# Nearest-node search of a graph layer: scores folded to the best of four nodes instead of the best of two

### Which function is being tuned?

```python
z = _lap_mul(A, x) @ W1 + b1
z = jax.nn.leaky_relu(z, negative_slope=0.1)
sq = jnp.sum(z * z, axis=-1)
d2 = sq[:, None] + sq[None, :] - 2.0 * (z @ z.T)
d2 = jnp.maximum(d2, 0.0)
S = jnp.exp(-jnp.sqrt(d2 + 1e-10) / (2.0 * sigma))
order = jnp.argsort(-S, axis=-1)
ranks = jnp.argsort(order, axis=-1)
S = jnp.where(ranks < k, S, 0.0)
out = _lap_mul(S + A, x) @ W2 + b2
x = _layernorm(x + out, axis=-1, eps=1e-05)
```

### What does the change do?

A score row is folded to the best of four nodes that lie 1024 apart, in place, into a row of 2048. ScalarE starts each of the two halves of the row with a copy of chunk 0 or 4, and VectorE folds chunks 1 to 3 and 5 to 7 into it, 1024 wide, from PSUM. A row of z_dram now holds four nodes, so four gathers bring 16 candidates, and the difference and the squares go over 16 of them. The squares of block b-2 come after the second copy of block b on ScalarE. Buffers for the candidates and the mapping from place to node are changed to match. The core of the diff:

```diff
+            def begin_fours(b, q, g):
+                act.wait_ge(scores_done, b * NS + (4 * g + 1))
+                if g == 0:
+                    act.wait_ge(row_free, b + 1)
+                act.activation(rows[q][:, g, :], ps[:, 0:2, :].rearrange("p c i -> p (c i)"), ACT.Copy
+                               ).then_inc(begun, 1)
             def square_diff(b, q):
                 act.wait_ge(diff_done, b + 1)
-                for c in range(2 * TOPK):
+                for c in range(4 * TOPK):
                     ins = act.activation(zg[q][:, c, :], zg[q][:, c, :], ACT.Square, accum_out=cand[q][:, c:c + 1])
                 ins.then_inc(diff_squared, 1)
...
-            with act.Fori(1, NB // 2) as g:
+            with act.Fori(1, NB // 2) as h:
                 for q in range(2):
-                    for cc in range(NS):
-                        keep_odd(g * 2 + q, cc)
-                        if cc == 5:
-                            square_diff(g * 2 + (q - 2), q)
+                    for g in range(2):
+                        begin_fours(h * 2 + q, q, g)
+                    square_diff(h * 2 + (q - 2), q)
...
             def fold(b, q, chunks):
                 for cc in chunks:
-                    dve.wait_ge(odd_ready, b * NS + (cc + 1))
-                    if cc == 0:
-                        dve.wait_ge(row_free, b + 1)
-                    even = ps[:, 2 * (cc % 4):2 * (cc % 4) + 2, :].rearrange("p c (n t) -> p (c n) t", t=2)[:, :, 0]
-                    dve.tensor_tensor(rows[q][:, cc * CH:(cc + 1) * CH], even, odd[:, cc % 4, :], ALU.max
-                                      ).then_inc(folded, 1)
+                    g, t = divmod(cc, 4)
+                    if t == 1:
+                        dve.wait_ge(begun, b * 2 + (g + 2))
+                    else:
+                        dve.wait_ge(folded, b * 6 + (3 + cc - g - 1))
+                    dve.wait_ge(scores_done, b * NS + (cc + 1))
+                    dve.tensor_tensor(rows[q][:, g, :], ps[:, 2 * t:2 * t + 2, :].rearrange("p c i -> p (c i)"),
+                                      rows[q][:, g, :], ALU.max).then_inc(folded, 1)
...
             def search(b, q):
-                fold(b, q, (0,))
                 best(b - 1, 1 - q)
-                fold(b, q, (1, 2, 3, 4))
+                fold(b, q, (1, 2))
                 find(b - 1, 1 - q)
-                fold(b, q, (5,))
+                fold(b, q, (3,))
                 negate(b - 2, q)
                 keep_pairs(b - 1, 1 - q)
                 order(b - 2)
+                fold(b, q, (5,))
+                place(b - 2)
                 fold(b, q, (6,))
-                place(b - 2)
+                keep_nearest(b - 2)
                 fold(b, q, (7,))
-                keep_nearest(b - 2)
...
             def difference(b, q, n):
                 pool.wait_ge(zg_sem[q], n * (16 * TOPK))
                 pool.wait_ge(zi_sem[q], n * 16)
-                pool.tensor_tensor(zg[q], zg[q], zi[:, q:q + 1, :].to_broadcast([P, 2 * TOPK, D]), ALU.subtract
+                pool.tensor_tensor(zg[q], zg[q], zi[:, q:q + 1, :].to_broadcast([P, 4 * TOPK, D]), ALU.subtract
                                    ).then_inc(diff_done, 1)
```

More of the change, by code:

```diff
@@ L37 @@
 HP = P // 2
-HSB = SB // 2
 CH = 512
@@ L131, in gnn_kernel @@
         rsum = sb("rsum", [P, SB])
+        part_at = -(-nc.sbuf_base // 32) * 32
         part = sb("part", [P, 2, SB])
@@ L152, in gnn_kernel @@
         stat = sb("stat", [P, 4, BS])
-        ncand = sb("ncand", [P, 2 * TOPK])
+        cands = sb("cands", [P, 2, 4 * TOPK])
+        ncand = sb("ncand", [P, 4 * TOPK])
         sums = nc.alloc_sbuf_tensor_at("sums", [P, 4, SB], F32, offset=sqp_at)
@@ L168, in gnn_kernel @@
         quarter_part = nc.alloc_sbuf_tensor_at("quarter_part", [P, 4 * RING + 1, 2, SB], F32R, offset=ring_at)
-        RAW2, HI2, LO2 = (4, 5, 6, 7, 8), (0, 1, 2, 3), (9, 10, 11)
+        RAW2, HI2, LO2 = (4, 5, 6, 7, 8), (0, 1, 2, 3), (10, 11, 9)
         y_parts = nc.alloc_sbuf_tensor_at("y_parts", [P, 2, 2, BS, D], F32R, offset=Y_at)
@@ L180, in gnn_kernel @@
         zst = nc.alloc_sbuf_tensor_at("zst", [P, 2, 2, P], F32R, offset=rsum_at)
-        odd = ystage2.rearrange("p a h b d -> p (a h) (b d)")
-        rows = [ring[:, 2, 4 * q:4 * q + 4, :].rearrange("p b i -> p (b i)") for q in range(2)]
+        rows = [ring[:, 2, 2 * q:2 * q + 2, :] for q in range(2)]
+        fours = [v.rearrange("p b i -> p (b i)") for v in rows]
         zi = ztmp[:, 0:2 * D].rearrange("p (q d) -> p q d", q=2)
-        zg = [part[:, 1, :], diag.rearrange("p b i -> p (b i)")]
-        zg = [v.rearrange("p (c d) -> p c d", d=D) for v in zg]
-        cand, best8 = [stat[:, 0, :], stat[:, 1, :]], stat[:, 2, :]
+        zg = [ystage2.rearrange("p a h b d -> p (a h b) d"),
+              nc.alloc_sbuf_tensor_at("zg1", [P, 2 * BS, D], F32, offset=part_at + SB * 4)[:, :, :]]
+        cand, best8 = [cands[:, q, :] for q in range(2)], stat[:, 2, :]
         slot8 = stat[:, 3, :].bitcast(U32)
@@ L257, in gnn_kernel @@
         f_step = sem("f_step")
-        odd_ready = sem("odd_ready")
+        begun = sem("begun")
         map_step = sem("map_step")
@@ L352, in plain, with nodes_of @@
             engine.sem_inc(passed, 1)
+        def nodes_of(f):
+            g, t = divmod(f, 4)
+            return z_dram[g * SB:(g + 1) * SB, t * D:(t + 1) * D].rearrange("(b p) d -> p b d", p=P)
         x_rows = x.rearrange("(i b p) d -> i p b d", b=BS, p=P)
@@ L422, in _ @@
             sp.wait_ge(z_step, Z_OPS * NS)
[L423 to L434, removed]
+            for b in range(NB):
+                if b > 1:
+                    sp.wait_ge(diff_done, b - 1)
+                sp.dma_start(zi[:, b % 2, :], nodes_of(b // BS)[:, b % BS, :]).then_inc(zi_sem[b % 2], 16)
             for v in range(4, 8):
@@ L616, in _ @@
                     turn_z(f - 1)
+            pe.wait_ge(zt_kept, NS)
+            pe.wait_ge(part_kept, 3 * NS)
             with pe.Fori(0, NB // 4) as g:
@@ L624, in _ @@
                         pe.wait_ge(part_kept, 3 * (cc + 1))
-                        pe.wait_ge(folded, g * (4 * NS) + (NS * q + cc + 1))
+                        if cc % 4:
+                            pe.wait_ge(folded, g * 24 + (6 * q + cc - cc // 4))
+                        else:
+                            pe.wait_ge(begun, g * 8 + (2 * q + cc // 4 + 1))
                         for c in range(2):
@@ L642, in turn @@
                 mm.then_inc(turned, 1)
-            pe.wait_ge(folded, 4 + NS * NB)
+            pe.wait_ge(folded, 3 + 6 * NB)
             pe.wait_ge(x_back, 16)
@@ L743, in store_z @@
                 act.wait_ge(zt_kept, f + 1)
-                act.dma_start(z_dram[f * HSB:(f + 1) * HSB, :].rearrange(
-                    "(b p) (t d) -> (p t) b d", p=HP, t=2), z_rows).then_inc(z_stored, 16)
+                act.dma_start(nodes_of(f), z_rows).then_inc(z_stored, 16)
             def first_of_z(f):
@@ L764, in _ @@
                         first_of_z(f - 3)
[L766 to L770, removed]
+            def begin_fours(b, q, g):
[4 more added lines that the diff above has]
+                               ).then_inc(begun, 1)
             def square_diff(b, q):
                 act.wait_ge(diff_done, b + 1)
-                for c in range(2 * TOPK):
+                for c in range(4 * TOPK):
                     ins = act.activation(zg[q][:, c, :], zg[q][:, c, :], ACT.Square, accum_out=cand[q][:, c:c + 1])
                 ins.then_inc(diff_squared, 1)
+            act.sem_inc(begun, 1)
             for b in range(2):
-                for cc in range(NS):
-                    keep_odd(b, cc)
-            with act.Fori(1, NB // 2) as g:
+                for g in range(2):
+                    begin_fours(b, b, g)
+            with act.Fori(1, NB // 2) as h:
                 for q in range(2):
-                    for cc in range(NS):
-                        keep_odd(g * 2 + q, cc)
-                        if cc == 5:
-                            square_diff(g * 2 + (q - 2), q)
+                    for g in range(2):
+                        begin_fours(h * 2 + q, q, g)
+                    square_diff(h * 2 + (q - 2), q)
             act.wait_ge(scores_done, NB * NS)
@@ L1009, in _ @@
             dve.wait_ge(zt_kept, NS)
-            dve.sem_inc(folded, 4)
+            dve.sem_inc(folded, 3)
             def fold(b, q, chunks):
                 for cc in chunks:
-                    dve.wait_ge(odd_ready, b * NS + (cc + 1))
-                    if cc == 0:
-                        dve.wait_ge(row_free, b + 1)
-                    even = ps[:, 2 * (cc % 4):2 * (cc % 4) + 2, :].rearrange("p c (n t) -> p (c n) t", t=2)[:, :, 0]
-                    dve.tensor_tensor(rows[q][:, cc * CH:(cc + 1) * CH], even, odd[:, cc % 4, :], ALU.max
-                                      ).then_inc(folded, 1)
+                    g, t = divmod(cc, 4)
+                    if t == 1:
```

(37 more changed lines are left out.)

### Where does the old version spend its time?

How to read it: one execution, slowest core, us unless ns; L and a number is a source line. 1 busy time by engine, 2 the same in 40 slices (tenths; PEclk the granted TensorE clock), 3 DMA queues, 4 the chain that set the end, 5 groups by cost and what they waited for, 6 DMA issues and landing times.

```text
span 2889.8 us, 32987 instructions
## 1 busy us (share of the span) xinstructions
PE 2601.1 (90%) x10210; PEld 1737.3 (60%) x10210; DVE 2415.8 (84%) x2156; ACT 1504.9 (52%) x2764; POOL 1129.6 (39%) x751
## 2 busy tenths in 40 slices
PE   2579899998999587999999999999869999999997
PEld 2234344455667464666666666666558778787786
DVE  6556656568899583999999999999968999999998
ACT  1333232235455473444444444444457778887786
POOL 0000000000000000444444444444449888898986
PEclk7799999999999798999999999999979999999999
DMA  9999999999999873111111111111179999999996
GB/s 403 422 422 421 421 421 421 418 374 403 396 380 330 245 263 134 41 40 41 39 39 38 40 41 41 40 41 41 64 245 396 372 384 406 403 409 383 383 406 261
DMA packets 165324, 756.38 MB, mean 262 GB/s; under 512 B 28529, under 2 KB 69618, under 8 KB 82930
## 3 DMA queue, kind: packets, MB, share of 16 engines
q1 hardware_dynamic: 136434, 700.66, 61.4%
q0 software_dynamic: 20480, 50.36, 5.5%
q10 hardware_dynamic: 8320, 4.19, 0.5%
HBM read 742.52 MB, written 12.62 MB: 261 GB/s over the span
## 4 chain that ended last, share of the span: by engine, by line
PE 54%; DMA 21%; DVE 9%; issue 6%; POOL 6%; ACT 4%; SPq 0%; ACTq 0%; POOLq 0%; DVEq 0%
PE ps L629 24%; DMA quarter<-at 10%; DMA quarter<-an 9%; PE ps L631 8%; PE ps L502 7%; PE ps L524 7%; PE ps L548 5%; DVE quarter_part L1103 4%; POOL diag L1289 3%; POOL ystage L1289 2%; ACT quarter_part L795 1%; DVE U L1178 1%; DMA z_dram<-part 1%; DVE part L885 1%; DMA d_dram<-dn 1%
## 5 line engine op out<-in xcount | busy, mean ns | idle before, releaser
L629 PE MATMUL ps<-z_hi,zst 128*128 128x512 f32 x2048 | 878.4, 487 | 2.5 <-DVEq L1010 2.5
L548 PE MATMUL ps<-quarter_part,q_hi 128*128 128x512 f32 x2048 | 640.1, 394 | 27.0 <-DVE quarter_part L1103 21.1
L1103 DVE TENSOR_TENSOR quarter_part<-quarter,quarter_part 128x2048 fp32r<-128x2048 f32 x256 | 598.7, 2378 | 42.5 <-ACT quarter_part L795 30.7
L502 PE MATMUL ps<-quarter,Y 128*128 128x512 f32 x1216 | 544.9, 610 | 44.4 <-DMA quarter<-at 40.8
L769 ACT ACTIVATE ystage<-ps 128x512 f32<-128x512 f32 x512 | 304.6, 595 | 505.6 <-PE ps L631 469.4
L795 ACT ACTIVATE quarter_part<-quarter 128x2048 fp32r<-128x2048 f32 x256 | 489.3, 1918 | 137.9 <-DMA quarter<-at 101.5
L548 PEld LDWEIGHTS ps<-quarter_part,q_hi 128*128 128x128 f32 x2048 | 385.6, 190 | 116.6 <-issue 27.0
L502 PEld LDWEIGHTS ps<-quarter,Y 128*128 128x128 f32 x1216 | 236.7, 196 | 345.2 <-issue 339.0
L629 PEld LDWEIGHTS ps<-z_hi,zst 128*128 128x128 f32 x2048 | 398.6, 195 | 49.1 <-DVEq L1010 3.4
L629 PE MATMUL ps<-z_lo,zst 128*128 128x512 f32 x1024 | 402.4, 393 | 0.0
L548 PE MATMUL ps<-quarter_part,q_lo 128*128 128x512 f32 x1024 | 402.2, 393 | 0.0
(11 more groups left out here) (126 smaller groups left out, 2725.2 us busy)
## 6 DMA issues: line engine op xcount, KB each, us to landing
quarter<-at SPq DMA_DIRECT2D x528, 1024.0 KB, 9.1
quarter<-an SPq DMA_DIRECT2D x112, 1024.0 KB, 22.7
U<-xt SPq DMA_DIRECT2D x2, 2048.0 KB, 9.7
z_dram<-part ACTq DMA_DIRECT2D x8, 512.0 KB, 10.8
Y<-xt SPq DMA_DIRECT2D x1, 4096.0 KB, 12.6
ztmp<-z_dram SPq DMA_DIRECT2D x64, 64.0 KB, 1.8
q_dram<-Y SPq DMA_DIRECT2D x8, 512.0 KB, 4.1
U<-x SPq DMA_DIRECT2D x8, 512.0 KB, 9.9
```

Source lines behind the costliest of these rows:

```text
L502: mm = pe.matmul(ps[:, pair + c, :], Y[:, col * BS + 2 * k + b, :], quarter[:, PLACES[4 * n + k], b, c * CH:(c + 1) * CH], start=(k + b == ...
L548: mm = pe.matmul(ps[:, pair + c, :], w[:, j * BS + 2 * k + b, :], quarter_part[:, a, b, c * CH:(c + 1) * CH], start=(j + k + b == 0 and a ...
L629: pe.matmul(ps[:, pair + c, :], zst[:, q % 2, w, :], v[:, cols], start=(t == 0), stop=False)
L1103: dve.tensor_tensor(quarter_part[:, LO2[v % len(LO2)], :, :], quarter[:, RAW2[v % len(RAW2)], :, :], quarter_part[:, HI2[v % len(HI2)], :, ...
```

### How fast was the old version?

| what | value |
|---|---|
| time, median of three runs (lowest to highest) | 2887.49 us (2883.04 to 2894.92) |
| time of the profiled execution | 2891.63 us |
| span of the profiled execution | 2889.8 us |
| TensorE matmul busy, whole span | 2601.1 us (90%) |
| VectorE busy | 2415.8 us (84%) |
| ScalarE busy | 1504.9 us (52%) |
| GpSimd busy | 1129.6 us (39%) |

### What did the forecast say?

TensorE's 14.8 us a block bounded the search before; afterwards a ring turn of 17.6 to 18.1 us would, adding 2.8 to 3.3 us over 62 turns, 175 to 205 us. From about 2886 us it predicted 3080 us (3045 to 3140).

### Faster or slower?

The edit cost 7.7% of the run time.

| | before | after |
|---|---|---|
| time, median of four runs (lowest to highest) | 2889.01 us (2883.04 to 2894.92) | 3112.07 us (3106.63 to 3115.72) |
| span of the profiled execution | 2889.8 us | 3113.9 us |
| TensorE matmul busy | 2601.1 us (90%) | 2665.8 us (86%) |
| VectorE busy | 2415.8 us (84%) | 2307.3 us (74%) |
| ScalarE busy | 1504.9 us (52%) | 1490.9 us (48%) |

The kernel became slower: ratio 1.0771, 95% interval 1.0741 to 1.0801, a difference of 223 us. The growth lies in the search. VectorE's first negate, the step that starts the decision on a block, began at 1171.86 us before and begins at 1172.45 after. The first of its two scans of the last block began 227 us later than before (first row before, second after), and the span grew by 224.1 us; what follows the search gave 3 us back.

What follows compares the result with a forecast made beforehand.

Steps and rivals of the forecast that it cites:

- the sum: In the search, 2.8 to 3.3 us more for each of 62 turns, 175 to 205 us of loss.
- the upper margin: The upper side of the 3045 to 3140 us range, allowing for a clock that falls when TensorE waits.
- TensorE bounds the search at 14.8 us a block: In the search, TensorE is always busy, 64 matmuls a block taking 14.8 us; VectorE's halved scans do not bound it.
- a turn of the ring takes 17.6 to 18.1 us: In the search, one turn from copy through gathers, difference, squares and negate to the next copy grows from 12.8 us.
- The wait for the gathered data: Between the four gathers and the difference: 1.9 us before, lengthened by 0 to 0.5 us by rows twice as long.
- Negate to the end of the copy: On VectorE, the last part of a turn, from negate to the end of the index copy: 0.3 us.
- the hops between GpSimd, ScalarE and VectorE: Passing from engine to engine within one turn of the search: about 0.3 us in all.
- the differences and the squares double: With 16 candidates, GpSimd's difference goes from 2.4 to about 4.8 us and ScalarE's squares from 2.4 to 4.8.
- TensorE stalls because the folds 5 to 7 stand behind negate: In the search, TensorE has only four pairs of banks and stalls: 2.8 to 3.3 us more a turn.
- at the end the last block costs 0.4 us more: At the search's end, the last block's scans save 4.4 us, its difference and squares add 4.8.
- The way to a time that isn't slower: Overlap with neighbouring work closes a turn within 14.8 us, staying near 2886 us; within 0.5%: 0.05, faster: 0.03.

### Why was the prediction right, and where a term was off?

The prediction gave 3080 us (3045 to 3140); 3112.07 us was measured. The main cause of the loss is a ring of dependences. VectorE, working on block b, first decides block b-2 (it waits for ScalarE's squares of that block) and only then copies the indices of block b-1 for the gathers; the squares need GpSimd's differences, these need the gathers, and these need the copy made one block earlier. So no block can be shorter than one turn. The wider candidates lengthened the turn from under 14.8 us, TensorE's time for a block, to 18.30 us in one turn read from the timeline and 18.47 us on average, and 62 turns cost some 228 us. Shown outright: with the copy put directly behind the scan, the decision behind the last fold and all the work kept, the kernel took 2875.85 us, against 2884.89 us for the kernel before on the same chip.

The mechanism was right, and the size came out too small. The loss was forecast as 175 to 205 us by the sum and was 223; the time lies within the range only by the upper margin, which was there for a clock that falls. The clock did fall, but the ring has no step on TensorE, and a longer turn made the difference: so far it was luck.

- That TensorE bounds the search at 14.8 us a block and VectorE's relief is worth nothing there: right. With the decision moved behind the last fold TensorE was busy for 250 of 250 us again, VectorE for 217 instead of 244, and the ratio to before was 0.9981 (0.9957 to 1.0004).
- That a turn of the ring takes 17.6 to 18.1 us: the mechanism was right, the size too small. Two of its terms were mis-sized. The wait for the gathered data was set at 1.9 plus 0 to 0.5 us and took 2.74 in the turn that was read and 2.86 on average: with rows of 2 KB instead of 1 KB the last gather's data came 0.87 us later in that turn (2.74 against 1.87). Negate to the end of the copy was set at 0.3 us, taken from a row where the three instructions came close behind each other; it took 0.56, as the first copy started 0.32 us behind a negate that had just been waited for, and 0.07 behind it before. The squares (4.81 for 4.8) and the gathers (4.73 for 4.7) were right, the difference was 0.2 too high (4.61 for 4.8), and the hops between GpSimd, ScalarE and VectorE were smaller than the 0.3 us allowed. The rest of the miss is that turns vary: 18.47 on average for the 18.30 of the turn read, by the longer mean wait for data and by two turns of over 20 us in which GpSimd stood 2.2 us between two gathers. That is 3.7 us of loss in each turn for the 2.8 to 3.3 forecast.
- That the differences and the squares double: right, 2.41 to 4.61 us for a difference and 8 to 16 squares at a pitch of 0.29 us. The Trainium skill, page "GPSIMD Engine Reference", section 3.1 on elementwise work, gives 4497 ns for an addition of two tensors of 2048 float32 elements; the trace agrees within 3% for the subtraction (4611 and 4616 ns on average).
- That TensorE stalls because the folds 5 to 7 stand behind negate: right. TensorE's waits for folds sum to 138 us in 1000 us after the change, one a block. With only negate and the copy exchanged, so that the folds still stood behind negate but the next gathers did not, the kernel took 2932.82 us: the stall comes from what negate waits for, not from its place alone. The folds behind negate, which do not need the squares, waited with it. The Trainium skill, page "PSUM — Partial Sum Buffer", section "Engine vs sequencer instructions", calls the queues of ScalarE, VectorE and GpSimd strictly first in, first out; the trace agrees: in 5 us of waiting at negate no fold went ahead of it.
- That at the end the last block costs 0.4 us more: wrong in sign, and small. From the first scan of the last block to the last negate it was 29.6 us before and is 28.1 after. The doubled work is there, but from the last block's first gather to its difference it was 14.4 us before and is 7.6 after, which the sum had put as equal; no run shows why. Against that stand a slower copy (3.25 us) and a slower last difference (6.53 us), which the sum did not have either.
- The way to a time that isn't slower, that differences and squares overlap neighbouring work so far that the ring closes in 14.8 us, did not occur: in the turn that was read each step began as the one before it ended, 0.03 us after it where ScalarE followed GpSimd.

### What carries over to other kernels?

Before work is added to an engine that has idle time, look for the ring that the work lies on: follow what each engine's program order ties to the block before, add up one turn from the rows, and compare it with the bottleneck's time for a block. A busy share says nothing of this; ScalarE at 37% of its time set the pace together with GpSimd at 49%, and halving its squares gave some 146 us back. Where a ring is too long, issue the request of the next block ahead of the use of the last answer: one exchange of two lines left 48 of the 223 us, and putting the use behind the independent folds as well left none.

### What did the runs show of the hardware that was not expected?

In the stalled search the granted clock of TensorE read 0.95 to 0.96 in windows of 250 us from 1250 to 2250 us. The full level is 2.4 GHz, the lower one 1.2 GHz, so these are means over stretches at both. The clock fell behind some of the waits in which TensorE stood for a fold: one of 3.00 us ended at 1524.57 us, and in the 5 us from 1525 the clock read 0.66. It did not set the time here, because no step of the ring is TensorE's. With slower matmuls in that turn TensorE's next wait was only 1.70 us, the clock behind it read 1.00, and the two turns took 18.34 and 18.35 us. In 1000 us the waits sum to 138 us, 2.6 us a turn of the 3.7 by which a turn grew; the rest is that slower work. With half of the squares left out most of these waits were under 1 us, and the clock read 1.00, as it did with the decision moved behind the last fold.

From negate to the next copy it took 0.06 or 0.07 us in 59 of 61 turns before, where negate had not been waited for, and 0.31 to 0.34 us in 60 of the 62 turns after, where it had. The other two are the decisions on the first two blocks, which are written out ahead of the loop: there negate had been waited for as well, 4.75 and 6.09 us, and the copy came 0.12 us behind it. So the wait alone does not make the gap. In the loop the place that the copy writes comes from the loop's counter; that this counts behind a wait is an inference, and no run tests it.

A gather of 128 rows from HBM took 2.7 us from issue to landing with rows of 1 KB and 3.5 to 3.6 us with 2 KB, as medians in a window of 60 us of each kernel.
